# A graph layer on one core: every scatter signals its end, and VectorE's index waits for the third scatter of the group ahead

**Trace summary.** The page is one execution under the profiler, slowest core; times in us unless marked ns, Lnnn a source line. Parts: engine busy times, 40 slices in busy tenths (PEclk is TensorE's granted clock), DMA queues, the critical chain, the costliest instruction groups (busy, mean ns, idle before and its releaser), DMA issues.

```text
span 2046.7 us, 43376 instructions
## 1 busy us (share of the span) xinstructions
PE 1730.3 (85%) x14441; PEld 1539.2 (75%) x14441; DVE 1762.8 (86%) x4540; ACT 1102.4 (54%) x2588; POOL 1639.8 (80%) x997
## 2 busy tenths in 40 slices
PE   4688888898888889888888988888898888889861
PEld 4577777787777778777777877777787777778861
DVE  6688888888889888888988988898898888888855
ACT  5555555555555555555555555555555555555520
POOL 2488888888888888888888888888888888888881
PEclk9899999999999999999999999999999999999975
DMA  9755555555555555555555555555555555555437
GB/s 308 183 85 93 85 85 90 87 77 92 87 85 84 93 83 78 94 85 84 90 88 84 79 93 83 85 94 86 83 87 85 84 89 90 84 76 86 57 35 259
DMA packets 301478, 197.22 MB, mean 96 GB/s; under 512 B 109233, under 2 KB 268497, under 8 KB 300740
## 3 DMA queue, kind: packets, MB, share of 16 engines
q0 software_dynamic: 139968, 63.76, 33.4%
q1 hardware_dynamic: 156520, 116.30, 21.3%
q10 hardware_dynamic: 4762, 14.29, 1.9%
HBM read 113.91 MB, written 80.31 MB: 95 GB/s over the span
## 4 chain that ended last, share of the span: by engine, by line
POOL 71%; issue 19%; DMA 4%; PE 3%; DVE 2%; SPq 1%; ACT 1%; POOLq 0%; DVEq 0%; ACTq 0%
POOL table L694 70%; DMA table<-area_g,index 3%; PE Mr_ps L1124 1%; SPq L474 1%; DMA area_g<-table 1%; PE Or_ps L1134 1%; DMA g_rows<-area_g 0%; DVE area_x L881 0%; DVE area_g L776 0%; PE Ys_ps L1076 0%; DVE stats L786 0%; PE Mr_ps L1036 0%; ACT area_h L511 0%; PE R_ps L1045 0%; DVE ends L761 0%
## 5 line engine op out<-in xcount | busy, mean ns | idle before, releaser
L694 POOL DMA_INDIRECT table<-area_g,index x972 | 1628.6, 1676 | 350.6 <-issue 291.0
L1124 PE MATMUL Mr_ps<-area_x 125*128 125x128 f32 x3136 | 472.6, 290 | 215.4 <-DVE area_x L881 210.5
L1124 PEld LDWEIGHTS Mr_ps<-area_x 125*128 125x128 f32 x3136 | 391.2, 193 | 314.2 <-DVE area_x L881 304.0
L889 DVE TENSOR_TENSOR xb_sb<-xb_sb,Or_ps 128x384 f32<-128x384 f32 (+1 forms) x480 | 281.6, 587 | 219.0 <-PE Or_ps L1134 215.3
L1134 PE MATMUL Or_ps<-G_r,area_x 128*128 128x128 f32 x3136 | 447.0, 281 | 15.8 <-DVE xb_sb L889 15.7
L881 DVE SCALAR_TENSOR_TENSOR area_x<-ramp,area_x 125x128 f32<-125x128 f32 x1568 | 451.4, 345 | 0.0
L1101 PE MATMUL R_ps<-OH,pay 128*101 128x512 bf16 (+1 forms) x1920 | 439.2, 337 | 3.2 <-DVE OH L867 2.4
L583 ACT COPY area_x<-Mr_ps 128x384 f32<-128x384 f32 (+1 forms) x480 | 243.5, 507 | 367.0 <-PE Mr_ps L1124 353.4
L1134 PEld LDWEIGHTS Or_ps<-G_r,area_x 128*128 128x128 f32 x3136 | 394.2, 194 | 18.2 <-issue 18.2
L867 DVE TENSOR_SCALAR OH<-wide,pos,valid 128x1226 bf16<-128x1226 f16 x640 | 389.8, 610 | 0.1
L554 ACT COPY area_g<-Ys_ps 128x387 f32<-128x387 f32 x324 | 155.8, 481 | 292.0 <-PE Ys_ps L1076 266.1
(11 more groups left out here) (121 smaller groups left out, 993.4 us busy)
## 6 DMA issues: line engine op xcount, KB each, us to landing
src_bc<-src_by_chunk_rows SPq DMA_DIRECT2D x162, 384.0 KB
ea_s<-in_edge_attr_dram SPq DMA_DIRECT2D x162, 96.0 KB
table<-area_g,index POOLq DMA_INDIRECT x972, 3.5
ea_r<-in_edge_attr_dram SPq DMA_DIRECT2D x32, 320.0 KB
table<-zeros ACTq DMA_DIRECT2D x2, 3136.0 KB, 19.6
G_s<-g_rows SPq DMA_DIRECT2D x162, 32.0 KB, 3.2
table<-b_rows ACTq DMA_DIRECT2D x1, 3136.0 KB, 16.5
area_h<-table SPq DMA_DIRECT2D x7, 448.0 KB, 8.6
```

Source lines behind the costliest of these rows:

```text
L694: pool.indirect_dma_start(tables[r], to, of, None, compute_op=ALU.add, engine_sem=over).then_inc(table_done[r], 16)
L889: dve.tensor_tensor(xb_sb[:, h0:h0 + k, :], xb_sb[:, h0:h0 + k, :], Or_ps[:, 0:k * P].rearrange("p (k c) -> p k c", c=P), ALU.add).then_in ...
L1124: last = pe.matmul(Mr_ps[:, i * P:(i + 1) * P], XT[0:SLOTS, (par + s) % 2, h0 + i - HIS[s], 0:P], LW[0:SLOTS, (par + 1 + j) % 2, i, :], st ...
```

**Timings so far.**

| | before |
|---|---|
| median time, us (lowest to highest) | 2044.47 (2044.42 to 2049.96) |
| the profiled execution's own time, us | 2048.54 |
| its span, us | 2046.7 |
| busy: PE, DVE, ACT, POOL | 85%, 86%, 54%, 80% |
| GpSimd's scatters (line 694) | 972, 1628.6 us busy |
| mean granted TensorE clock | 0.975 |

**Computes.**

```python
h = jnp.maximum(_layernorm(x, axis=-1), 0.0)
# row = src, col = dst, norm = edge_weight
msg_x = norm[:, None] * h[col]
agg   = jax.ops.segment_sum(msg_x, row, num_segments=6250)
msg_e = norm[:, None] * edge_attr                 # 32 features of each edge
agg_e = jax.ops.segment_sum(msg_e, row, num_segments=6250)
out   = x + jnp.concatenate([agg, agg_e], axis=1) @ W + b
```

**Change tried.** Each scatter raises `sent`, and the index waits for it.

Before, only the last of the six scatters of a group raised `sent`; now each does, so that the final value and ScalarE's wait are six times as large and mean the same. New is a wait of VectorE ahead of the index of group t: for `sent` to reach 6t - 3, the end on GpSimd of the third scatter of group t-1. VectorE works through its instructions in order, so that all that stands behind the index in its program waits as well.

```diff
-                  (rows_set, 2 * NG), (later_set, NG), (index_set, NG), (sent, NG), (slot_taken, TURNS * STEPS + 2 * (TURNS - 2)),
+                  (rows_set, 2 * NG), (later_set, NG), (index_set, NG), (sent, NG * CH), (slot_taken, TURNS * STEPS + 2 * (TURNS - 2)),
...
                 if i == 0:
-                    after(act, sent, n * STEPS + s - 3)
+                    after(act, sent, (n * STEPS + s - 3) * CH)
                 act.copy(rows[:, s, k0:k0 + k, :], Ys_ps[:, 0:k * C1].rearrange("p (k c) -> p k c", c=C1)).then_inc(rows_set, 1)
...
                         to, of = bass.IndirectOffsetOnAxis(index[:, s, k:k + 1], 0), rows[:, s, k, 0:F]
-                        over = sent if k == CH - 1 else None
                         if in_main[0]:
-                            pool.indirect_dma_start(tables[r], to, of, None, compute_op=ALU.add, engine_sem=over).then_inc(table_done[r], 16)
+                            pool.indirect_dma_start(tables[r], to, of, None, compute_op=ALU.add, engine_sem=sent).then_inc(table_done[r], 16)
                         else:
                             pool.reg_alu(bound, pool.zero_reg, N - 1, ALU.add)
                             pool.indirect_dma_start(tables[r], to, of, None, bounds_check=bound, oob_is_err=False,
-                                                    compute_op=ALU.add, engine_sem=over).then_inc(table_done[r], 16)
+                                                    compute_op=ALU.add, engine_sem=sent).then_inc(table_done[r], 16)
...
             def make_index(n, s):
                 t = n * STEPS + s
                 dve.wait_ge(rows_set, t * 2 + 2)
+                after(dve, sent, t * CH - 3)
                 dve.scalar_tensor_tensor(later[:, s, :], rows[:, s, :, F], limit[:, 0:1], never[:].to_broadcast([P, CH]), ALU.is_gt, ALU.mult).then_inc(later_set, 1)
```

**Estimate beforehand.** Two chains at one pace, GpSimd's scatters and the TensorE, VectorE and ScalarE step of 11.9 us, were taken to bound the kernel. 2044.5 + 21 (later end) - 6 (credit) gave about 2060 us, range 2038 to 2078 us.

**After the run.** The edit cost 0.76% of the run time.

| | before | after |
|---|---|---|
| median time, us (lowest to highest) | 2046.22 (2044.42 to 2049.96) | 2063.53 (2060.51 to 2064.73) |
| ratio to before, 95% interval | | 1.0076 [1.0064, 1.0088] |
| span of the profiled execution, us | 2046.7 | 2061.2 |
| its own time, us | 2048.54 | 2063.1 |
| mean granted TensorE clock | 0.975 | 0.974 |

What follows compares the result with a forecast made beforehand.

Steps and rivals of the forecast that it cites:

- The wait holds VectorE back by about 8 scatters, 16 us, paid once early: VectorE's new wait ahead of its indices: a hold of about 8 scatters, 16 us in all, paid once early in the run.
- Afterwards it ties the steps to GpSimd, and GpSimd should not starve: After the early hold: VectorE's steps follow GpSimd, which keeps a lead of three scatters, about 6 us.
- The end moves by 21 us, from the last index at 1964.65 to scatter 963's end at 1986.1: End of the run: the last index needs scatter 963, so the end comes some 21 us later at GpSimd's old pace.
- GpSimd gets 6 us back, as the phase between it and VectorE is fixed: GpSimd's scatters: a fixed phase can shrink their 126 us of stretching; 6 us credited, mostly in first turns and last.
- a shorter step by a better phase: Compute step: fixed phase removes most stretching, step 0.15 us shorter, 24 us over 160 steps, end about 2036 us; faster 0.20.
- Its guess that a scatter is stretched when its start meets a one-hot product: GpSimd's scatters: those starting during a one-hot product of VectorE seem stretched; 1676 ns mean against 1546 ns at least.
- The signal itself is priced at nothing: GpSimd's signal on every scatter: claimed to cost nothing.

**Why the prediction was right, and which of its terms were off.**

**The main cause.** VectorE lost the lead that it had over GpSimd, and that lead was what kept the work behind the last index out of the end. Before, the last index was made at 1964.7 us, when 951 of the 972 scatters had ended, and the 42.6 us of window sums behind it ended 3.8 us after the last scatter. With the wait the last index may come only when 963 have ended; it came at 1982.8 us, and the window sums ended 15.0 us later than before, 21 us after the last scatter. With the wait for the last of the 162 groups alone, VectorE waited once, 20.8 us, and the kernel took 2067.7 us, 0.99% more than before [0.82%, 1.15%]; the full change, measured twice, cost 0.76% and 0.96%.

**"The wait holds VectorE back by about 8 scatters, 16 us, paid once early": right.** It was 16.7 us in four waits between 81 and 117 us. There the steps are light, 6.3 to 7.5 us against 11.3 to 13.1 us for six scatters, and that is when most of the lead is won. But the sum of the prediction has no term for it and counts only the end. That was a gap: with the wait for the first five groups alone, and nothing tied at the end, the kernel still took 0.60% more [0.43%, 0.76%] and the last index came 12.9 us later. The chain of steps keeps its own length of 11.9 us and makes up next to nothing, and so a hold in the first turn is still there 1,850 us later. Nor does the prediction say how a hold of 16 us becomes a loss of 21 us: before, VectorE was 8 scatters too early for the wait at the 80th index and 12 too early at the last. In the first profile of the full change the sixth index came 15.0 us later than before, the 122nd 15.4 us and the last 18.2 us.

**"Afterwards it ties the steps to GpSimd, and GpSimd should not starve": a tie that seldom holds.** Between 200 and 1900 us VectorE waited 1.1 us for a scatter in the first profile of the full change and 5.9 us in the second, as both sides run at the same 11.9 us a group. In the first profile the work of 141 of the 148 indices there started 1.0 to 1.7 us after the end of the scatter that it had to wait for. In the kernel with the wait for the first five groups alone, where nothing holds them, all 73 indices up to 1000 us did the same. GpSimd did not starve: it stood idle ahead of its scatters for 347.2 us against 350.6. With the wait for the first five groups and the last one, and none for the 156 between, the kernel took 2066.8 us where the full change took 2067.0 us on the same chip; the intervals of the two ratios reach some 3.5 us to either side.

**"The end moves by 21 us, from the last index at 1964.65 to scatter 963's end at 1986.1": the right mechanism, and a few us too much.** The last index moved by 18.2 us, since scatter 963 ended 3.7 us sooner in the profile after. In that profile the wait held the two indices ahead of the last by 1.99 and 1.89 us and not the last itself, which started 0.2 us behind scatter 963's end; in the second profile it held the last one too, by 0.86 us. The last window add moved by 15.0 us, since the work behind the index took 39.4 us instead of 42.6. The second of the two was not foreseen. In that stretch the granted clock of TensorE was 0.85 and 0.66 instead of 0.61 and 0.58, of a full 2.4 GHz, the lower of its two levels being 1.2 GHz. Over eight profiles of the kernels told of here, this work took 39.4 to 41.2 us in the five where the clock was 0.66 to 0.70 in its second half, and 42.6 to 42.8 us in the three where it was 0.50 to 0.58. Why the clock fell later is open. What TensorE did ahead of the last index doesn't tell it: in the 21 us ahead there were 127 matmul records at a clock of 0.92 in the first profile of the full change, and 132 at 0.92 in the second, where the clock behind fell to 0.57 and 0.50 and the work took 42.8 us. So this isn't a gain to count on. The Trainium skill, page "TensorE: Matmul & The Clock Gate", section "What's actually happening", has TensorE's clock at two levels by how busy it was; the traces agree as to the levels, with stretches at 1.00 and at 0.50 and the means of others between them.

**"GpSimd gets 6 us back, as the phase between it and VectorE is fixed": not shown.** The scatters took 1674 ns in the mean against 1676, 1.4 us over all 972. The 3.7 us by which scatter 963 came sooner stand against a second profile of the full change in which it came 1.4 us later than before. In the kernel with the first five waits and the last it came 6.7 us sooner, with the first five alone 0.5 us later, so the credit can't be ruled out either. In eight profiles of seven kernels the mean of a scatter lay between 1672 and 1678 ns, with the wait and without. The other way that the prediction named, a shorter step by a better phase, didn't happen: 42 steps took 500.6 us against 500.3. Its guess that a scatter is stretched when its start meets a one-hot product fits the trace, but other instructions of VectorE do the same (last section).

**"The signal itself is priced at nothing": right.** With a signal on every scatter and no wait the ratio was 1.0004 [0.9994, 1.0013].

**The sum.** 18.2 us for the last index, less 3.2 us for the shorter work behind it, less 0.5 us in reading the tables back, is the 14.5 us between the two spans; the medians differ by 17.3 us. The forecast was 2060 us, and the larger part of its chances, 0.67, was on slower. That 2063.5 us lies so close is in part luck: the credit of 6 us stands in the sum for a faster GpSimd, and what came off the 21 us in that profile was 3.7 us in scatter 963 and 3.2 us in the work behind the last index, which the sum doesn't have. Measured again, the full change took 2067.0 us, 21.7 us over the kernel before, as the sum without the credit would have it.

Left open: whether the last turns could give the lead back if their steps were lighter. With the holds of the first turn alone they gave back 0 to 1.4 us.

**What to carry to other kernels.**

When two chains run at one pace, ask what the faster one's lead is used for before it is limited: here most of it was won in 43 us of the first turn, was invisible in the waits for 1,800 us, and let the 42 us of work behind the last hand-over start some 21 us sooner. To price a wait between them, look at its first and its last instance, not at the mean; the instances between may all be free. And a limit on the lead passes the slower chain's variation on to the end: from one profile of the changed kernel to the other the end of scatter 963 moved by 5.1 us and the last index by 5.0 us. The changed kernel's 8 executions spread over 2060.5 to 2071.1 us and the 29 of the kernel before over 2044.3 to 2050.3 us, which fits; it doesn't show it, as the clock behind the last index varied too.

**What the runs showed of the hardware.**

A scatter of GpSimd was longer when it started while VectorE ran one of its 16-bit one-hot products, and wasn't when the product started later in it. Before, and then after:

```profile
1006.27 0.67 DVE L867 TENSOR_SCALAR OH<-wide,pos,valid 128x1226 bf16<-128x1226 f16 x1
1007.18 0.60 DVE L867 TENSOR_SCALAR OH<-wide,pos,valid 128x1226 bf16<-128x1226 f16 x1
...
1005.60 1.55 POOL L694 DMA_INDIRECT table<-area_g,index  x1 [0.30 <-issue]
1007.45 1.75 POOL L694 DMA_INDIRECT table<-area_g,index  x1 [0.30 <-issue]
```

```profile
1021.02 0.67 DVE L867 TENSOR_SCALAR OH<-wide,pos,valid 128x1226 bf16<-128x1226 f16 x1
1021.93 0.60 DVE L867 TENSOR_SCALAR OH<-wide,pos,valid 128x1226 bf16<-128x1226 f16 x1
...
1020.35 1.55 POOL L693 DMA_INDIRECT table<-area_g,index  x1 [0.30 <-issue]
1022.20 1.75 POOL L693 DMA_INDIRECT table<-area_g,index  x1 [0.30 <-DVE index L817]
```

In both, the product that starts 0.67 us into a scatter leaves it at 1.55 us, and the one that is under way when the next scatter starts, with 0.33 us to go, makes it 1.75 us. The Trainium skill, page "SBUF — State Buffer", section "Who interferes with whom", describes a pair of ports that VectorE's two-port modes and GpSimd take from each other for a whole instruction, so that the other blocks. The trace agrees in kind, with 0.20 us more at 0.33 us of overlap; no run here moved the product alone, so the cause is argued and not shown. From 900 to 1300 us of the kernel before, 54 scatters started during such a product and took 1.79 us in the mean, longer the more of it was left (1.75 us at 0.33 us left, 1.91 us at 0.50), and the 25 that started while VectorE ran nothing took 1.56 us. The products aren't alone in this: 7 scatters that started with 0.67 or 0.68 us left of VectorE's 125x960 f32 instruction on `area_x` took 2.10 us, while 7 that started during its reduction `rank`, with up to 0.96 us left, took 1.55 us.

What was not expected is that both engines fall into the same pattern again after the change. The second scatter shown starts 0.35 us behind the index of the 81st group in both, though it is the 471st scatter before and the 479th after. This may be why a wait that fixes the phase found nothing to gain.
